# An output projection added up in two parts, and identity products in two waits of TensorE, at the end of a fused kernel

### Which function is being tuned?

```python
def mixer(x):                                   # x: layer norm of h
    xi, res = split(x @ W_in)                   # 384 channels each
    u = silu(causal_conv(xi) + conv_b)
    delta, B, C = split(u @ W_x)                # 48, 16, 16
    delta = softplus(delta @ W_dt + b_dt)
    y = selective_scan(u, delta, A, B, C) + u * D
    return (y * silu(res)) @ W_out              # 384 -> 192

def ffn(x):                                     # x: layer norm of h
    up, gate = split(bitlinear(x, w_in, g_in))  # 192 -> 2 * 512
    return bitlinear(silu(gate) * up, w_out, g_out)

h = h + mixer(layernorm(h))
h = h + ffn(layernorm(h))
```

### What does the change do?

The output projection of the last quarter is split. `out_part`, at step 92 and ahead of that step's `sum_y`, adds channel tiles 0 and 1 of all three token tiles; `out_rest`, after the last gate, adds channel tile 2 in the same banks. Before, all three channel tiles were added after the last gate. Three products of the identity with itself, 384 columns wide, are put ahead of the transposes of the last quarter's first FFN product, and five ahead of those of its second; they write bank 0, which nobody reads then. The jobs that may use banks 1 to 4 start two steps later in the table, and bank 0 is no longer among theirs.

```diff
+AT.update({("out_part", LAST): STEPS - 4})
...
+           ("out_part", (("out", 0), ("out", 1))),
...
-            JOBS += [(kind, q, i) for kind, i in jobs]
-WIDE_FROM = JOBS.index(("out", NQ - 1, 0))
+            JOBS += [(kind, q, i) for kind, i in jobs if (kind, q, i) not in JOBS]
+WIDE_FROM = JOBS.index(("q2", NQ - 2, 0))
...
-        open_ = range(6, 8) if i < FRONT_JOBS else range(5, 8) if i < WIDE_FROM else range(8)
+        open_ = range(6, 8) if i < FRONT_JOBS else range(5, 8) if i < WIDE_FROM else range(1, 8)
...
+            def warm_up(n):
+                for _ in range(n):
+                    mm(bank(0)[:, 0:QT], ident, ident.unsqueeze(1).broadcast_to([128, NTL, 128]), True, True)
+
+            def out_part(q):
+                pe.wait_ge(sem("yg_done"), CT * q + CT - 1)
+                for j in range(2):
+                    o_ = begin("out", q, j)
+                    for k, i in enumerate((2,) if j else (0, 1)):
+                        for m in range(CT - 1):
+                            pe.matmul(o_[:, D * k:D * (k + 1)], part(sres, q, m)[:, 128 * i:128 * (i + 1)],
+                                      w_out_sb[:, m, :], start=k == 0 and m == 0, stop=False, skip_group_check=True)
+
+            def out_rest(q, j):
+                pe.wait_ge(sem("yg_done"), CT * (q + 1))
+                o_ = job_bank("out", q, j)
+                for k, i in enumerate((2,) if j else (0, 1)):
+                    ins = pe.matmul(o_[:, D * k:D * (k + 1)], part(sres, q, CT - 1)[:, 128 * i:128 * (i + 1)],
+                                    w_out_sb[:, CT - 1, :], start=False, stop=True, skip_group_check=True)
+                done(ins, "out")
+
...
                 for j in range(2):
                     for q in due("out%d" % j, g):
-                        out_proj(q, j)
+                        if q < LAST:
+                            out_proj(q, j)
+                        else:
+                            out_rest(q, j)
+                for q in due("out_part", g):
+                    out_part(q)
                 for q in due("q1", g):
+                    if q == LAST:
+                        warm_up(3)
                     turn_q1(q, 0)
                     turn_q1(q, 1)
                 for kind in ("gate", "up"):
...
                     turn_q2(q, 0)
                     turn_q2(q, 1)
                 for q in due("q2b", g):
+                    if q == LAST:
+                        warm_up(5)
                     turn_q2(q, 2)
                 for q in due("f2a", g):
                     ffn_out(q, 0)
```

### Where does the old version spend its time?

The page is one execution under the profiler, slowest core; times in us unless marked ns, Lnnn a source line. Parts: engine busy times, 40 slices in busy tenths (PEclk is TensorE's granted clock), DMA queues, the critical chain, the costliest instruction groups (busy, mean ns, idle before and its releaser), DMA issues.

```text
span 500.5 us, 5088 instructions
## 1 busy us (share of the span) xinstructions
PE 383.7 (77%) x1484; PEld 213.8 (43%) x1484; DVE 404.2 (81%) x484; ACT 337.7 (67%) x601; POOL 367.0 (73%) x288
## 2 busy tenths in 40 slices
PE   4999898776989559987868699886646776665863
PEld 1336576443545235553434356543322442332523
DVE  2441556469989999899899989999999999889665
ACT  1124553587677877767898768896986776897261
POOL 3006650078889889699989999989889999989611
PEclk9999999897999698996895899987987897887975
DMA  8990000092000137100004450000147000000000
GB/s 318 176 163 2 1 2 2 12 386 110 1 1 3 65 130 256 55 1 4 1 1 139 190 175 0 25 4 0 64 165 274 2 17 9 1 1 0 0 25 24
DMA packets 11611, 35.10 MB, mean 70 GB/s; under 512 B 2384, under 2 KB 6272, under 8 KB 11360
## 3 DMA queue, kind: packets, MB, share of 16 engines
q1 hardware_dynamic: 11184, 33.99, 21.4%
q10 hardware_dynamic: 400, 0.79, 0.5%
HBM read 33.40 MB, written 1.38 MB: 69 GB/s over the span
## 4 chain that ended last, share of the span: by engine, by line
PE 31%; DVE 24%; POOL 24%; issue 13%; ACT 6%; DMA 1%; DVEq 0%; POOLq 0%; ACTq 0%
PE PS L606 20%; DVE PS L1328 11%; POOL big L478 11%; POOL big L484 8%; PE PS L836 7%; DVE big L1343 2%; PE PS L756 2%; DVE big L1337 2%; ACT PS L1014 1%; DMA bc<-in_cw_dram 1%; DVE PS L1334 1%; DVE big L1427 1%; POOL big L522 1%; ACT big L1023 1%; DVE big L1289 1%
## 5 line engine op out<-in xcount | busy, mean ns | idle before, releaser
L836 PE MATMUL PS<-big,eighth 128*128 128x384 f32 x384 | 166.2, 570 | 62.3 <-POOL big L484 61.3
L478 POOL TENSOR_TENSOR big<-big,bc 128x768 f32<-128x768 f32 x96 | 174.6, 1831 | 3.1 <-DMA bc<-bc_rows 3.0
L1328 DVE TENSOR_TENSOR_SCAN PS<-PS,big 128x768 f32<-128x768 f32 x96 | 168.5, 1755 | 7.4 <-ACT PS L1014 5.1
L836 PEld LDWEIGHTS PS<-big,eighth 128*128 128x128 f32 x384 | 80.5, 220 | 134.1 <-POOL big L484 81.9
L1014 ACT ACTIVATE PS<-big,Aneg 128x384 f32<-128x384 f32 x192 | 103.8, 573 | 39.4 <-DVE big L1343 25.3
L484 POOL TENSOR_TENSOR big<-big,bc 128x768 f32<-128x768 f32 x60 | 108.7, 1812 | 27.5 <-DVE big L1337 27.2
L1023 ACT ACTIVATE big<-big,guard,Ahalf 128x380 f32<-128x380 f32 x192 | 122.3, 690 | 0.0
L1337 DVE SCALAR_TENSOR_TENSOR big<-big,PS 128x768 f32<-128x768 f32 x60 | 57.0, 950 | 5.4
L443 POOL TENSOR_TENSOR big<-bc,cst_sb 96x1536 f32<-96x1536 f32 x8 | 22.0, 2752 | 42.0 <-ACT bc L924 31.7
L606 PE MATMUL PS<-big 128*64 128x34 f32 (+3 forms) x400 | 39.6, 274 | 1.5 <-ACT big L1157 1.5
L606 PE MATMUL PS<-big,w_in_sb 96*128 96x384 f32 x96 | 36.8, 524 | 1.5 <-DVE big L1289 0.8
(11 more groups left out here) (159 smaller groups left out, 465.6 us busy)
## 6 DMA issues: line engine op xcount, KB each, us to landing
bc<-bc_rows SPq DMA_DIRECT2D x32, 768.0 KB, 4.5
bc<-in_x_cols_dram SPq DMA_DIRECT2D x3, 512.0 KB, 6.5
bc<-in_x_cols_dram SPq DMA_DIRECT2D x1, 1536.0 KB, 8.8
big<-in_f_in_dram SPq DMA_DIRECT2D x1, 768.0 KB, 11.4
out_dram<-h SPq DMA_DIRECT2D x4, 192.0 KB, 2.0
bc<-in_cw_dram ACTq DMA_DIRECT2D x1, 576.0 KB, 5.6
h<-in_bo_dram SPq DMA_DIRECT2D x3, 192.0 KB, 16.8
w_in_sb<-in_w_in_dram SPq DMA_DIRECT2D x1, 576.0 KB, 16.6
```

Source lines behind the costliest of these rows:

```text
L478: P.tensor_tensor(pair(vR[:, g % VRING]), part(du, q, m).unsqueeze(1).broadcast_to([128, PAIR, QT]), rows_of(g, 0), ALU.mult).then_inc(sem ...
L836: ins = pe.matmul(y_sum, eighth[:, :], vR[:, g % VRING, QT * e:QT * (e + 1)], start=False, stop=True, skip_group_check=True)
L1328: V.tensor_tensor_scan(h_, h_, vR[:, g % VRING], 0.0, ALU.mult, ALU.add).then_inc(sem("scan_done"), 1)
```

### What were the times without the change?

| | before |
|---|---|
| time, median of 3 runs | 503.27 us (502.94 to 504.51) |
| span of the profiled execution | 500.5 us |
| TensorE busy | 383.7 us (77%) |
| VectorE busy | 404.2 us (81%) |
| ScalarE busy | 337.7 us (67%) |
| GpSimd busy | 367.0 us (73%) |
| last instruction of a step of the scan (`sum_y` of step 95) ends | 470.7 us |

### What happened to the run time?

The edit saved 0.67% of the run time.

| | before | after |
|---|---|---|
| time, median (10 runs each) | 503.11 us (501.41 to 504.51) | 499.42 us (497.96 to 503.05) |
| ratio, 95% interval | | 0.9933 (0.9917 to 0.9948) |
| span of the profiled execution | 500.5 us | 497.2 us |

A forecast was written before the change was run, and what follows sets the result against it. From the last scan on, waits were taken to run through TensorE: last state sum, output projection, first and second FFN product. Gains of 1.2 + 1.4 + 0.9 = 3.5 us gave 499.8 us, range 498.5 to 502.0.

The forecast's parts named there:

- The shorter projection after the last gate: Output projection: 6 of 18 instructions remain after the last gate, about 1.05 us, so the second addition ends about 1.8 us earlier.
- The early part of the projection: Ahead of step 92's state sum: 12 instructions, 2.5 to 4 us, mostly absorbed by waits; last sum ends about 0.6 us later.
- the net gain of the split: Output projection: second addition about 1.8 us earlier, last state sum about 0.6 us later, net gain 1.2 us.
- The clock held by three identity products: First FFN product: twelve instructions at clock 1.00 take about 2.7 us, not 5.32; counted as 1.4 us.
- The limit: Behind the first FFN product, VectorE has nine passes of 0.69 us of its own, so 1.4 us counted, not 2.6.
- The second FFN product: Twelve transposes take 2.84 us at clock 0.50; five identity products ahead gain 0.9 us of a possible 1.9.
- the doubt: Second FFN product: the five identity products end some 2.5 us before the transposes; the clock may fall before the end.
- The sum: End of kernel: 1.2 + 1.4 + 0.9 = 3.5 us gained, so 499.8 us.
- The way to slower: Clock stays half, last state sums 2.5 us late, identity products outlast waits by 1 us each: about 507 us; slower 0.05.

### Why was the prediction right?

The change took 0.67% off the time, 503.11 to 499.42 us, where 499.8 us was forecast. The main causes are two of nearly the same size: the output projection has 1.88 us less to do between the last gate and the additions, and the first FFN product runs at the full TensorE clock, which brings the end of VectorE's passes 1.81 us forward. A third piece, the second FFN product, brought 0.62 us in the profiled execution.

**The shorter projection after the last gate: forecast 1.8 us, measured 1.88.** From the gate to the second addition the kernel took 4.27 us before and 2.39 after. With the split alone and no identity products it was 2.39 us too, with the products alone 4.20; the time of the split alone was 501.0 us, ratio 0.9957.

**The early part of the projection was to delay the last state sum by 0.6 us: wrong, it cost nothing.** Its twelve instructions took 3.37 us ahead of the sum of step 92, as estimated (2.5 to 4), but TensorE had caught up by step 95, where the last sum still waited 0.20 us for VectorE (0.20 to 0.76 us in the seven profiles with one early part at this place). The estimate put the early part behind eight slow sums of 0.68 us each. Only four of them, those of step 91, stand ahead of it; the other four are the sum of step 92, which now comes behind it, when the clock is up, and at 0.34 us an instruction. From start to start the early part takes 3.21 us; the waits ahead of the last three sums give back 1.43 of them, the sum of step 92 1.35, and those of steps 93 and 94 0.43, since they run back to back at 0.34 us an instruction in place of 0.39. The estimate counted the waits and little more. There is little to spare, though: with the early part issued twice at the same place the last sum came 1.57 us later. So the net gain of the split was 1.88 us, not 1.2.

**The clock held by three identity products: forecast 1.4 us, measured 1.81.** The twelve instructions of the first FFN product took 5.30 us at a granted clock of 0.50 before, and 2.76 us at 1.00 after. That the products did it, and not the earlier arrival, is shown: with the split and without them the clock fell in the 2.34 us of idle time ahead, the twelve took 4.92 us, and the stretch up to VectorE's ninth pass 9.19 us, against 7.45 with them. The limit was foreseen rightly: once the products come fast enough, ScalarE and VectorE set the pace, so that a saving of 2.54 us on TensorE is worth 1.81.

The Trainium skill, "TensorE: Matmul & The Clock Gate", section "HAM oscillation — how this bites in real kernels", tells of a kernel whose short bursts of matmuls fall back to the half clock in each wait for a transfer, and advises to arrange the work so that TensorE stays busy. These traces agree in kind, with a wait for other engines in place of a transfer, and a shorter one than the 3 to 5 us of that example: 4.92 us for the twelve instructions after 2.34 us of idle time, 2.76 us where products filled all but 0.40 us of it.

**The second FFN product: forecast 0.9 us of a possible 1.9 by five products that end 2.5 us ahead; measured 0.62, and not shown to be the doing of the five.** With the five left out the last stretch was 5.22 us, exactly as with them, 5.84 before: the clock rose on its own just behind the transposes, in time for the last eight products. The cause that this step of the sum named did not act there, so that its size was near is luck; the doubt, that the clock may fall before the end, was the point. The stretch varies, though: 3.93 to 5.22 us in the five profiles with the five products, 5.22 to 5.84 in the three without any in that wait, so what the five are worth in the mean is not settled. With five the wait still ends in 2.44 to 2.86 us of idle time, and the clock fell just ahead of the transposes, or within them, or not at all. With seven or eight, 1.56 or 0.92 us of idle time, it held in all six profiles taken: transposes in 1.53 us, the last stretch 3.93 us, the possible 1.9 us in full. Those two kernels took 498.29 and 497.85 us, ratios 0.9910 and 0.9909 to the kernel before; the change itself, timed beside the first of them, took 499.28 us, ratio 0.9919. The intervals of these ratios overlap, so the further gain of seven or eight is shown by the profiles and not by the times.

**The sum.** The forecast was 1.2 + 1.4 + 0.9 = 3.5 us: two terms were too small, by 0.7 and 0.4 us, and the third too large by 0.3, so that the sum lies nearer the measured time than its terms do. From the start of the last scan step to the last addition the profiles give 1.88 + 1.81 + 0.62 = 4.31 us, the medians 3.7 us, and the ratio 2.6 to 4.2 us. That 4.31 us lies above this interval is put down, without being shown, to what varies from execution to execution. Ahead of the change, in fourteen profiles of these kernels the last scan step starts between 463.88 and 467.38 us, and in the profile of the changed kernel 1.03 us later than in the one before it, of which 0.86 us were there at the first scan step. What causes that spread was not looked into. Behind it, the last stretch of the kernel before was profiled once, at 5.84 us with the clock down to the end, and with the split alone, which leaves it as it was, it took 5.42. The way to slower was put at about 507 us; its terms, 2.5, 1 and 1 us on 503.3, make 507.8, or 506.0 with 1.8 off for the shorter projection, and none of the three came about.

**What stays open.** With the early part of the projection ahead of the last state sum, at step 95, the profile shows the gate 2.15 us later, but two kernels so built took 499.20 and 498.42 us, no more than their counterparts with the part at step 92 (499.42 and 498.29). With the part issued twice at step 95 the time did grow, by 2.8 us where the profile has 4.08. In both kernels with one part there the profiled execution is the slowest one timed (500.61 and 500.42 us), and in it the sums ahead of the early part ran at half clock; that other executions keep the clock up there, and lose less, would fit, and was not tested. That a late place costs time is thus shown only by the profiles and by the double dose.

### What carries over to other kernels?

Where a wait of TensorE is followed by products on the path, read the granted clock of those products: a few products of the identity into an idle bank cost nothing here, where they ended inside the wait, and by the profiles they were worth 1.81 us ahead of the first FFN product and 1.29 us more in the second wait once they reached to within 1.6 us of its end. Products that stopped 2.85 us short of it left the clock to chance here. Split an accumulation by the operand that comes last and add the rest early, but put the early part where the engine still has slack before the next thing on the path: one pass at step 92 was free, a second one there cost 1.57 us.

### What did the runs show of the hardware that was not expected?

The same idle time does not always end at the same clock. Five products at full clock, then 2.85 or 2.86 us of nothing, then the twelve transposes: in the profile of the change the clock fell at about 489.1 us, 0.46 us ahead of the transposes (2.82 us); in its second profile it fell 0.6 us into them (2.28 us); with the whole projection 1.1 us into them (1.86 us); and with the early part at step 95 it did not fall at all (1.53 us). All four have the same products and the same wait, at other times of the execution. The last two (the transposes in TensorE's timelines):

```profile
489.74 1.86 PE L833 MATMUL PS<-cst_sb,big 128*128 128x128 f32 x12 [2.86 <-DVE big L1444]
...
492.43 1.53 PE L834 MATMUL PS<-cst_sb,big 128*128 128x128 f32 x12 [2.85 <-DVE big L1448]
```

The Trainium skill, in the section "What's actually happening" of "TensorE: Matmul & The Clock Gate", says that the chip watches the activity on a schedule that runs on its own and does not restart with a kernel, so that the point of change varies from run to run; the four outcomes agree with a point of change that varies, and no run here shows the schedule itself.

The way up varies as well. In the change the clock rose about 3.0 us after the transposes began, in time for the last eight products, 0.83 us; before the change TensorE was busy for most of 5.1 us at the same place, from 492.26 to 497.32 us, and the clock stayed at 0.50 to the end (stretch of 1 us, columns as above):

```profile
496.00:497.00 1.00, 1.00 (x8) 0.91 (x6) 0.18 (x1) 0.00 (x0) 0.00 (x0) 0.50 0.00 0
```
